# A four-layer network in one program: routing and experts joined in one block, the output projection's first input read during attention, low-rank splits moved

## The chip, the core and the metric

The kernel runs on one core of one Trainium2 chip. The metric is the device time of one execution in microseconds, lower is better. The core has five engines that run their own instruction lists side by side and wait for one another through semaphores: PE (TensorE, matmuls), DVE (VectorE), ACT (ScalarE), POOL (GpSimd) and SP (SyncE), which here only issues DMA transfers. POOL issues some too.

## What is computed

x has 32x32 tokens of 512 floats. Four layers are added onto it. The change lies in layer 1 and in the preparation of layer 2:

```python
# layer 1: attention over a paged cache, its output projection, then a mixture of 8 experts
h = attention(x, ...)                       # 32 heads of 128
h = einsum('bse,de->bsd', h, Wo)            # output projection
selected = argmax(h @ gate_w.T + gate_b)    # one expert for each token
x = x + where(selected == j, h @ expert_w[j].T + expert_b[j])
# layer 2: an adapter of rank 16 per sequence, then a dense layer with a mixed low-rank part
out = h2 @ W.T + b + einsum(h2, A, probs, B)
```

Matmuls keep nearly full fp32 accuracy by splitting each operand into a high part (rounded to a shorter float) and a low part (the rest), and adding three products: high by high, high by low, low by high (`three_passes`, L118 to L122). Every weight that comes in must so be split before PE can use it.

## The kernel before

The program is a row of phases. Each is one `nc.Block()`, in which every engine has its own list of instructions; a block ends when all engines are done with it. `run_steps` (L68) writes a loop with its first and last steps unrolled.

**Attention** (`attention_phase`, L1156) works through 32 batches of 8 key heads. ACT copies each head's output to `a_ob` (L1291); SP stores a whole batch of 512 KB to the DRAM tensor `o_scr` (`store`, L1241), and waits for all stores at the end.

**Output projection** (`output_projection`, L1469, with the general `accumulate_phase`, L691). It runs 32 steps, one per head. The weight tile of a step goes through `WeightStream`: SP loads it (L523), ACT makes the high part (L529), POOL the low part (L533), with two slots. Of the attention output, the other operand, SP reads four heads at a time, 2 MB, from `o_scr` into a ring of two (`load_extra`, L1484), DVE makes its high and low part (`wo_mh` L1492, `wo_ml` L1494), and PE does 24 matmuls per step (8 token tiles times three passes) into `wo_acc`. ACT copies the sums, tokens on the partitions, to `x_tokens` (L1500).

**Routing** (`route_phase`, L1536). SP loads four small tensors (`r_gw`, `r_gb`, `r_before`, `r_tile_no`), fills `x_slots` in DRAM with zeros, loads the operands of the folded low-rank weight (`lr_a`, `lr_fa`, `lr_wb`) and three low-rank parts (`lr_raw`), clears the semaphores of the finished phases (`sem_clear`), and waits for the scatter. PE turns `x_tokens` (L1584), ACT and DVE copy the result to `r_x_t` (L1676, L1627); then come the gate product for 512 tokens at a time (L1592), a copy (L1680) and eight small transposes (L1596). DVE then goes through a chain in which each step waits for the one before: scores, the first of the largest per token (a loop over the 8 experts, L1633 to L1636), the rank of a token within its expert (PE, L1599 and L1600), running sums over token tiles and experts in loops, `slot_of` (L1658), and last the expert of each of the 15 slot tiles (`tile_expert`, L1660 to L1663). POOL scatters the eight token tiles to `x_slots` (L1693) and then makes the low parts of the three low-rank parts (L1696), whose high parts ACT has made (L1683). PE folds layer 2's weights in two steps (L1605, then L1609 and L1611) with DVE scaling in between (`lr_mixed`); ACT and DVE split the result (L1685, L1670).

**Experts** (`expert_phase`, L1699), a block of its own. For each of 15 slot tiles SP loads 128 token rows (L1733) and the 1 MB of the tile's expert in two halves (L1738), and once the biases of all experts, spread over the partitions (2 MB, L1740). ACT makes high parts (`e_wh` L1753, `slots_hi` L1755), DVE and POOL low parts (`e_wl` L1793 and L1765, `slots_lo` L1795), PE turns tile t and then multiplies tile t-1 (`e_px` L1822, `e_py`), DVE adds the bias (`e_y` L1787) and POOL stores the rows to `y_slots` (L1771). Weights, token rows and sums have two buffers each. **Collecting** (`collect_phase`, L1831) gathers the rows back, and `low_rank_phase` follows.

## Time and profile before

| what | us |
|---|---|
| median of 3 runs (lowest, highest) | 1779.44 (1777.16, 1779.67) |
| the profiled execution | 1780.99 |
| its span in the trace | 1779.3 |
| PE busy in the span | 1614.5 (91%) |
| DVE, ACT, POOL busy | 1141.6, 873.0, 676.1 |
| mean granted PE clock, share of full | 0.957 |

The span is the time from the first to the last recorded instruction; some 1.7 us of the execution lie outside it. Times in rows are microseconds from the span's start. In a timeline a row has the start, the duration, the engine, the line of the kernel, the operation, output<-inputs with shapes, and in brackets the engine's idle time before it with what ended it. A row that ends in x8 stands for eight instructions in a row, its duration reaching from the first's start to the last's end. A row with an L number in `three_passes` or in `arithmetic` (L129, L132) is a helper's; the tile names tell the place. "SPq" is a DMA issue on SP.

### The profile page before, as it was taken

The page shows a single profiled execution, that of the slowest core. Times are in us where ns is not written, and L with a number is a line of the kernel's source. Part 1 is how long each engine was busy: PE and PEld are TensorE (multiplying, and loading weights), DVE is VectorE, ACT ScalarE, POOL GpSimd, SP SyncE. Part 2 cuts the span into 40 slices and gives each one's busy share as a digit, 9 for nine tenths or more (in the row PEclk, how much of TensorE's full clock was granted, in tenths as well). Part 3 has the DMA queues.
Part 4 walks back from the last instruction along what each step waited for, and adds up shares of the span by engine and source line. Part 5 has one row for each costly group of instructions (what it writes and reads, how often), then busy time and mean ns, then how long its engine had stood idle before and what let it go on. Part 6 is the DMA issues. An engine that isn't in the chain of part 4 may idle for free. (4 is left out here: it accounts for less than half of the span.)

```text
span 1779.3 us, 34333 instructions
## 1 busy us (share of the span) xinstructions
PE 1614.5 (91%) x9864; PEld 1409.3 (79%) x9864; DVE 1141.6 (64%) x2941; ACT 873.0 (49%) x2032; POOL 676.1 (38%) x681
## 2 busy tenths in 40 slices
PE   4899896999999799999999999996999974869988
PEld 3788675888887699999999999996788833647767
DVE  5444445998993488888888888874355533753663
ACT  2211113544553599999999999985111123521110
POOL 0122125556653245555555555552322225640000
PEclk9899997999999899999999999998999986969999
DMA  4511345344334588888888888874444267820112
GB/s 157 194 48 47 101 148 183 103 129 130 126 109 137 185 266 285 275 288 295 268 282 294 279 275 289 293 256 130 142 144 141 84 244 256 316 78 24 59 47 89
DMA packets 221250, 320.04 MB, mean 180 GB/s; under 512 B 19746, under 2 KB 163906, under 8 KB 219012
## 3 DMA queue, kind: packets, MB, share of 16 engines
q1 hardware_dynamic: 200276, 244.03, 41.8%
q0 software_dynamic: 20912, 75.25, 12.4%
q8 instruction: 32, 0.52, 0.1%
q14 instruction: 30, 0.25, 0.0%
HBM read 265.12 MB, written 54.08 MB: 179 GB/s over the span
## 5 line engine op out<-in xcount | busy, mean ns | idle before, releaser
L1267 POOL TENSOR_SCALAR a_pn<-a_pr,a_rc 128x544 f32<-128x544 f32 x256 | 196.1, 766 | 278.3 <-DVE a_rc L1391 272.7
L1449 PE MATMUL a_oo<-a_ptm,a_vb 128*128 128x128 f32 x2048 | 271.9, 276 | 4.0 <-DMA a_vb<-in_v_rows,a_vidx 2.0
L1449 PEld LDWEIGHTS a_oo<-a_ptm,a_vb 128*128 128x128 f32 x2048 | 253.7, 191 | 8.0 <-issue 5.5
L1382 DVE CUSTOM_DVE_ANT_0 a_sm<-a_sc,a_mask 128x544 f32<-128x544 f32 x256 | 185.4, 724 | 52.2 <-PE a_sc L122 46.8
L1318 ACT ACTIVATE a_pr<-a_sm,a_mx 128x544 f32<-128x544 f32 x256 | 192.2, 751 | 53.3 <-DVE a_mx L1382 50.8
L1364 DVE TENSOR_TENSOR a_kl<-a_kb,a_kh 128x544 fp32r<-128x544 f32 x256 | 186.0, 727 | 0.4 <-ACT a_kh L1301 0.4
L120 PE MATMUL a_sc<-a_kh,xh 128*128 128x256 f32 (+1 forms) x512 | 169.4, 331 | 10.1 <-DVE a_kl L1364 10.1
L120 PE MATMUL q_acc<-q_wh,xh 128*128 128x512 f32 x384 | 159.6, 416 | 9.7 <-POOL q_wl L956 9.2
L1301 ACT ACTIVATE a_kh<-a_kb 128x544 fp32r<-128x544 f32 x256 | 166.8, 652 | 0.0
L1435 PE MATMUL a_tpm<-ident_sb,a_pn 128*128 128x128 f32 x1024 | 154.2, 273 | 1.9 <-DVE a_ptn L1347 1.5
L122 PE MATMUL q_acc<-q_wh,xl 128*128 128x512 f32 x384 | 153.2, 399 | 0.0
L121 PE MATMUL q_acc<-q_wl,xh 128*128 128x512 f32 x384 | 152.5, 397 | 0.0
L1285 ACT ACTIVATE a_ptm<-a_tpm 128x512 f32<-128x512 f32 x256 | 150.3, 587 | 1.4 <-PE a_tpn L1436 1.3
L121 PE MATMUL a_sc<-a_kl,xh 128*128 128x256 f32 (+1 forms) x512 | 148.2, 289 | 0.0
L122 PE MATMUL a_sc<-a_kh,xh 128*128 128x256 f32 (+1 forms) x512 | 147.9, 289 | 0.0
L966 POOL TENSOR_TENSOR q_qr<-q_qc,q_qs 128x512 f32<-128x512 f32 x80 | 102.9, 1287 | 108.0 <-PE q_tp L1103 77.1
L1152 POOL DMA_INDIRECT a_vb<-in_v_rows,a_vidx x128 | 132.6, 1036 | 26.1 <-issue 24.3
L1435 PEld LDWEIGHTS a_tpm<-ident_sb,a_pn 128*128 128x128 f32 x1024 | 120.8, 142 | 2.3 <-issue 1.7
L120 PE MATMUL wo_acc<-slots_hi,wo_mh 128*128 128x512 f32 x256 | 102.3, 400 | 14.9 <-DVE wo_ml L1494 14.9
L120 PEld LDWEIGHTS a_sc<-a_kh,xh 128*128 128x128 f32 x512 | 97.8, 191 | 14.1 <-DVE a_kl L1364 10.9
L533 POOL TENSOR_TENSOR slots_lo<-slots_raw,slots_hi 128x512 fp32r<-128x512 f32 x32 | 50.4, 1574 | 143.1 <-ACT slots_hi L529 143.1
L121 PE MATMUL wo_acc<-slots_lo,wo_mh 128*128 128x512 f32 x256 | 102.2, 399 | 0.0
(311 smaller groups left out, 3787.1 us busy)
## 6 DMA issues: line engine op xcount, KB each, us to landing
a_kb<-in_kT_pages SPq DMA_DIRECT2D x512, 128.0 KB, 4.5
qk_scr<-q_st SPq DMA_DIRECT2D x80, 256.0 KB, 2.3
gu_raw<-in_w_gu SPq DMA_DIRECT2D x33, 512.0 KB, 4.0
a_qk<-qk_scr SPq DMA_DIRECT2D x32, 512.0 KB, 6.1
o_scr<-a_ob SPq DMA_DIRECT2D x32, 512.0 KB, 4.4
wo_o<-o_scr SPq DMA_DIRECT2D x8, 2048.0 KB, 8.5
e_raw<-in_w_e SPq DMA_DIRECT2D x30, 512.0 KB, 5.5
q_raw<-in_w_qkv SPq DMA_DIRECT2D x12, 1024.0 KB, 5.3
```

What stands on the lines that cost most here:

```text
L120: nc.tensor.matmul(out, w_hi, x_hi, start=start, stop=False)
L121: nc.tensor.matmul(out, w_hi, x_lo, start=False, stop=False)
L122: return nc.tensor.matmul(out, w_lo, x_hi, start=False, stop=stop)
L1152: self.nc.gpsimd.indirect_dma_start(self.values[s][:, j, :], None, self.d["v_rows"], bass.IndirectOffsetOnAxis(ap=self.rows[s][:, j:j + 1] ...
L1267: nc.gpsimd.tensor_scalar(pn[v][:], pr[v][:], rc[:, v:v + 1], 1.0, ALU.mult, ALU.mult).then_inc(normed, 1)
L1285: nc.scalar.activation(ptm[q][:], tpm[q % 2][:], ACT.Copy).then_inc(moved_m, 1)
L1301: nc.scalar.activation(pages(kh[v], 0, PAGES_ALL), kb[slot][:, :, h, :], ACT.Copy).then_inc(high, 1)
L1318: nc.scalar.activation(pr[v][:], sm[v][:], ACT.Exp, bias=mx[:, v:v + 1], scale=-1.0, accum_out=den[:, v:v + 1]).then_inc(exped, 1)
L1364: nc.vector.tensor_tensor(pages(kl[v], 0, PAGES_ALL), kb[slot][:, :, h, :], f32(pages(kh[v], 0, PAGES_ALL)), ALU.subtract).then_inc(low, 1)
L1382: nc.vector.tensor_tensor_reduce(out=sm[v][:], in0=sc[v][:, SCORES], in1=mask[s][:], scale=-ATT_SCALE, scalar=3e38, op0=ALU.add, op1=ALU.m ...
L1435: nc.tensor.transpose(tpm[v][:, j, :], pn[v][:, j * P:(j + 1) * P], g["ident"][:])
L1449: nc.tensor.matmul(oo[:, v, :], vb[s][:, j, h * D:(h + 1) * D], ptm[u % 4][:, j, :], start=j == 0, stop=False)
```

## The change

1. Attention's last two batches: batch 30 is stored, then batches 0 to 30 of the first four heads are read from `o_scr` into a buffer in the room of the rotary tables (`first_outputs`), while batch 31 is computed. Of batch 31 the first group of heads is copied from SBUF to SBUF, the others are stored one by one. The output projection's first ring buffer is then full at its start and has no load.
2. Output projection: after the first weight tile SP clears the old semaphores and loads the three low-rank parts. DVE splits them in five pieces after its own work of steps 2 to 6 (high and low part both on DVE).
3. Routing and experts are one block. The gate product is token-major: for each token tile four products with the turned tokens stationary and the 8 gate columns moving, between the transposes. DVE's loops over 8 experts and 8 tiles become wide operations: a product with descending numbers and a maximum for the first largest, and sums over distances 1, 2, 4 for running sums.
4. Once the tile table is known (`tiles_known`), SP loads the weights of slot tiles 0 and 1, before it waits for the scatter; then token tile 0; after `folding`, token tile 1 (its room holds `lr_a`) and the biases (in the room of `x_tokens`). Each engine's expert steps stand behind its routing and folding work in its list.
5. Buffers: `x_t`, the raw expert weights and layer 3's gate room share the room of the rotary tables; `rope` lives through the program. `y` takes the room of `lr_fa`, `zero` and `lr_a` that of the weight slots.

```diff
@@ attention_phase, SP @@
-                for s in range(2):
-                    store(B - 2 + s, s)
-                    sp.wait_ge(stored[s], 16 * (B // 2))
+                store(B - 2, 0)
+                sp.wait_ge(stored[0], 16 * (B // 2))
+                sp.wait_ge(stored[1], 16 * (B // 2 - 1))
+                first = first_outputs(g)
+                sp.dma_start(first[:, 0:B - 1, :], g["o_scr"][0:B - 1, :, 0:G].rearrange("b p r -> p b r")).then_inc(first_in, 16)
+                sp.wait_ge(o_moved, NU - HK + 1)
+                sp.dma_start(first[:, B - 1, :], ob[1][:, 0, :]).then_inc(first_in, 16)
+                for h in range(1, HK):
+                    sp.wait_ge(o_moved, NU - HK + h + 1)
+                    sp.dma_start(g["o_scr"][B - 1, :, h * G:(h + 1) * G], ob[1][:, h, :]).then_inc(stored[1], 16)
+                sp.wait_ge(first_in, 32)
+                sp.wait_ge(stored[1], 16 * (B // 2 - 1 + HK - 1))
@@ output_projection @@
-        ring = [c.sb(f"wo_o{n}", [P, B, P]) for n in range(2)]
+        ring = [first_outputs(g), c.sb("wo_o1", [P, B, P])[:]]
...
+            if isinstance(t, int) and t == 0:
+                sp.sem_clear(old_semaphores)
+                lr.load_parts(sp, d)
-            if u % REP:
+            if u % REP or early(t, 1):
                 return
...
+            if isinstance(t, int) and LR_FROM <= t < LR_FROM + len(lr.pieces):
+                lr.split_piece(dve, t - LR_FROM)
@@ LowRankWeights @@
+    def split_piece(self, dve, j):
+        n, cols = self.pieces[j]
+        if j == 0:
+            dve.wait_ge(self.part_in, 16 * len(self.PARTS))
+        self.nc.vector.tensor_copy(self.hi[n][:, cols], self.raw[n][:, cols]).then_inc(self.part_hi, 1)
+        dve.wait_ge(self.part_hi, j + 1)
+        self.nc.vector.tensor_tensor(self.lo[n][:, cols], self.raw[n][:, cols], f32(self.hi[n][:, cols]), ALU.subtract)
@@ expert_phase (routing and experts), SP @@
                 lr.load(sp, d)
-                sp.sem_clear(old_semaphores)
+                sp.wait_ge(x_zeroed, 16)
+                sp.wait_ge(tiles_known, 1)
+                for t in range(2):
+                    expert = expert_of(mybir.EngineType.SP, t)
+                    for h in range(2):
+                        weights(t, t, expert, h)
                 sp.wait_ge(scattered, 16 * TT)
+                rows(0, 0)
+                sp.wait_ge(folding, 1)
+                rows(1, 1)
+                sp.dma_start(bias, d["L1_ffn_expert_b"]....to_broadcast([P, EXPERTS * H])).then_inc(e_bias_in, 16)
+                run_steps(sp, SLOT_TILES, 2, load)
@@ PE @@
+                def gate(t):
+                    pe.wait_ge(x_odd if t % 2 else x_even, t // 2 + 1)
+                    for k in range(KT):
+                        last = nc.tensor.matmul(pz[:, t, :], x_t[:, k, t * P:(t + 1) * P], gw[:, k, :], start=k == 0, stop=k == KT - 1)
+                    return last
+                turn(0)
+                turn(1)
                 pe.wait_ge(w_in, 64)
...
+                for t in range(TT):
+                    if t + 2 < TT:
+                        turn(t + 2)
+                    last = gate(t)
                 last.then_inc(logits, 1)
@@ DVE @@
-                for j in range(E):
-                    tt(sel[:, :, j], eq[:, :, j], taken[:], ALU.is_gt)
-                    tt(taken[:], taken[:], eq[:, :, j], ALU.max)
+                tt(eq[:], eq[:], rank_e.rearrange("p (o e) -> p o e", o=1).to_broadcast([P, TT, E]), ALU.mult)
+                chain(nc.vector.reduce_max(mx[:], eq[:], AX_X))
+                tt(sel[:], eq[:], mx[:].rearrange("p (t o) -> p t o", o=1).to_broadcast([P, TT, E]), ALU.is_equal)
...
-                for t in range(1, TT):
-                    tt(place[:, t, :], place[:, t - 1, :], p_rank[:, 1, t - 1, :], ALU.add)
+                chain(nc.vector.tensor_copy(run_t[0][:, PAD:, :], p_rank[:, 1]))
+                for j, by in enumerate((1, 2, 4)):
+                    src, dst = run_t[j % 2], run_t[1 - j % 2]
+                    tt(dst[:, PAD:, :], src[:, PAD:, :], src[:, PAD - by:PAD - by + TT, :], ALU.add)
...
-                for e in range(E):
-                    chain(nc.vector.scalar_tensor_tensor(tile_e[:], tile_no[:], start[:, e + 1:e + 2], tile_e[:], ALU.is_ge, ALU.add))
+                tt(past[:], tile_no[...].to_broadcast([P, SLOT_TILES, E]), ends, ALU.is_ge)
+                chain(nc.vector.reduce_sum(tile_e[:], past[:], AX_X))
...
+                dve.sem_inc(tiles_known, 1)
@@ ACT: the expert high parts follow this @@
                 act.wait_ge(folding, 1)
                 nc.scalar.activation(lr.fold_hi[:], p_fold[:], ACT.Copy).then_inc(fold_hi, 1)
+                run_steps(act, SLOT_TILES, 2, high_parts)
@@ POOL: the expert low parts follow the scatter @@
-                for n in range(len(lr.PARTS)):
-                    pool.wait_ge(part_hi, n + 1)
-                    nc.gpsimd.tensor_tensor(lr.lo[n][:], lr.raw[n][:], f32(lr.hi[n][:]), ALU.subtract).then_inc(part_lo, 1)
+                run_steps(pool, SLOT_TILES, 2, low_part)
```

## Rows read from the trace of the kernel before

**Rows 1.** Table of stretches: busy us of each engine, granted clock, DMA share, GB/s

```profile
1233.30:1247.80 14.50, 0.00 (x0) 0.00 (x0) 2.00 (x3) 1.26 (x2) 1.94 (x2) 0.54 0.75 236
1247.80:1430.80 183.00, 181.84 (x768) 145.85 (x768) 83.62 (x62) 23.12 (x34) 48.44 (x31) 0.99 0.41 122
1431.00:1477.00 46.00, 25.02 (x88) 12.70 (x88) 14.49 (x65) 8.61 (x10) 18.60 (x12) 0.74 0.62 236
...
1477.00:1550.00 73.00, 51.34 (x219) 39.52 (x220) 44.90 (x55) 37.49 (x43) 38.92 (x41) 0.84 0.94 338
```

**Rows 2.** Timeline of the seam before the projection: start us, us, engine line op [idle]

```profile
1233.01 0.28 ACT L1291 ACTIVATE a_ob<-a_oo 128x128 f32<-128x128 f32 x1 [1.53 <-PE a_oo L1450]
...
1236.76 0.35 SPq L523 DMA_DIRECT2D slots_raw<-in_w_o  x1
...
1239.69 0.63 ACT L529 ACTIVATE slots_hi<-slots_raw 128x512 fp32r<-128x512 f32 x1 [6.40 <-DMA slots_raw<-in_w_o]
1240.40 1.26 POOL L533 TENSOR_TENSOR slots_lo<-slots_raw,slots_hi 128x512 fp32r<-128x512 f32 x1 [13.37 <-ACT slots_hi L529]
...
1246.41 0.63 ACT L529 ACTIVATE slots_hi<-slots_raw 128x512 fp32r<-128x512 f32 x1 [6.09 <-DMA slots_raw<-in_w_o]
...
1247.86 0.77 PE L120 MATMUL wo_acc<-slots_hi,wo_mh 128*128 128x512 f32 x1 [14.88 <-DVE wo_ml L1494]
```

**Rows 3.** Output projection: DVE's timeline at tile 4, and from the waits

```profile
1267.49 1.81 DVE L1492 CAST wo_mh<-wo_o 128x1024 fp32r<-128x1024 f32 x1 [4.48 <-DMA wo_o<-o_scr]
1269.33 1.23 DVE L1494 TENSOR_TENSOR wo_ml<-wo_o,wo_mh 128x1024 fp32r<-128x1024 f32 x1
...
PE wo_acc L120 <- DVE wo_ml L1494: 14.9, 1, 14.9
```

**Rows 4.** Timeline of routing, PE and DVE

```profile
1444.17 0.66 PE L1596 MATMUL r_pz<-ident_sb,r_z_t 8*128 8x8 f32 x8 [0.68 <-ACT r_z_t L1680]
...
1450.39 1.34 DVE L129 TENSOR_TENSOR r_place<-r_place,r_rank 128x8 f32<-128x8 f32 x7 [0.82 <-PE r_rank L1600]
...
1451.84 3.78 PE L1605 MATMUL r_fold<-lr_a,lr_fa 128*128 128x128 f32 x16 [1.56 <-DMA lr_wb<-in_w_wb]
...
1455.16 0.17 DVE L1658 CAST slot_of<-r_slot 128x8 int32<-128x8 f32 x1
...
1458.85 5.85 PE L1609 MATMUL r_fold<-lr_wb,lr_a 128*128 128x512 f32 x8 [3.22 <-DVEq L1668]
...
1464.53 1.88 PE L1611 MATMUL r_fold<-lr_wb,lr_mixed 128*128 128x512 f32 x4
```

**Rows 5.** DMA issues of routing: KB each, median us to landing

```profile
x_slots<-r_zero SPq DMA_DIRECT2D x1, 3840.0 KB, 13.5
...
x_slots<-x_tokens,slot_of POOLq DMA_INDIRECT x8, 2.7
...
r_tile_no<-in_tile_no SPq DMA_DIRECT2D x1, 7.5 KB, 2.0
```

**Rows 6.** Timeline of POOL and SP at the end of routing

```profile
1442.38 1.21 SPq L1529 DMA_DIRECT2D lr_raw_w_wb<-in_w_wb  x1
...
1464.68 0.97 POOL L1693 DMA_INDIRECT x_slots<-x_tokens,slot_of  x1 [0.30 <-issue]
...
1469.20 6.65 POOL L1696 TENSOR_TENSOR lr_lo_w_wb<-lr_raw_w_wb,lr_hi_w_wb 128x3072 fp32r<-128x3072 f32 x1
1477.14 0.33 SPq L1733 DMA_DIRECT2D slots_raw<-x_slots  x1
```

**Rows 7.** Expert stage, PE's timeline: first transposes and first product

```profile
1479.91 1.12 PE L1822 MATMUL e_px<-ident_sb,slots_raw 128*128 128x128 f32 x4 [13.50 <-DMA slots_raw<-x_slots]
...
1492.50 0.78 PE L120 MATMUL e_py<-e_wh,slots_hi 128*128 128x512 f32 x1
```

**Rows 8.** Table of stretches within routing

```profile
1446.50:1451.00 4.50, 1.12 (x4) 0.93 (x4) 2.84 (x20) 0.00 (x0) 0.00 (x0) 0.50 1.00 421
...
1463.50:1466.50 3.00, 2.91 (x7) 0.95 (x5) 0.00 (x0) 0.05 (x1) 2.67 (x3) 1.00 0.53 216
```

More of the change, by code:

```diff
@@ L1513, in __init__, with stage @@
         self.fold_hi, self.fold_lo = kept.sb("lr_fold_hi", [P, H], F32R), kept.sb("lr_fold_lo", [P, H], F32R)
-    def stage(self, c):
-        self.a = c.sb("lr_a", [P, KT, P])
+    def stage(self, c, slots):
+        self.a = slots.raw[1].rearrange("p (k c) -> p k c", k=KT)
         self.fa = c.sb("lr_fa", [P, KT, 2 * P])
@@ L1557, in route_phase, with expert_of @@
         p_fold = c.ps("r_fold", [P, H])
+        W = KT * H
+        PIECES = [slice(h * W // 2, (h + 1) * W // 2) for h in range(2)]
+        CUT = W // 8
+        room = g["rope"][:].rearrange("p c a t d -> p (c a t d)")
+        raw = [room[:, n * W:(n + 1) * W] for n in range(2)]
+        wh, wl = ([c.sb(f"e_w{x}{n}", [P, W], F32R) for n in range(2)] for x in ("h", "l"))
+        zero = slots.raw[0]
+        bias = xt[:].rearrange("p t f -> p (t f)")
+        y = [lr.fa[:].rearrange("p k c -> p (k c)")[:, n * H:(n + 1) * H] for n in range(2)]
+        xh, xl = ([part[n].rearrange("p (k s) -> p k s", k=KT) for n in range(2)] for part in (slots.hi, slots.lo))
+        py = [c.ps(f"e_py{n}", [P, H]) for n in range(2)]
+        tiles_known = c.sem("route_tiles_known")
+        e_w_in = [[c.sem(f"expert_w_in{n}_{h}") for h in range(2)] for n in range(2)]
+        e_x_in, e_stored = ([c.sem(f"expert_{x}{n}") for n in range(2)] for x in ("x_in", "stored"))
+        e_bias_in, e_gate, e_w_hi, e_w_lo, e_w_lo_g, e_turned, e_x_hi, e_x_lo, e_done, e_y_done = (
+            c.sem(f"expert_{n}") for n in ("bias_in", "gate", "w_hi", "w_lo", "w_lo_gpsimd", "turned", "x_hi", "x_lo", "done", "y_done"))
+        def expert_of(engine, t):
+            return nc.values_load_multi_w_load_instructions(
+                tile_expert[0:1, at(t)], engines=[engine], min_val=0, max_val=EXPERTS - 1,
+                skip_runtime_bounds_check_because="a tile's expert is clamped to the last one")[1][0]
         w_in, link, logits, chosen, ranked, placed, scattered, zero_set, x_zeroed = (
             c.sem(f"route_{n}") for n in ("w_in", "chain", "logits", "chosen", "ranked", "placed", "scattered", "zero_set", "x_zeroed"))
-        turned, x_even, x_odd, products, moved = (c.sem(f"route_{n}") for n in ("turned", "x_even", "x_odd", "products", "moved"))
-        part_hi, part_lo, mixing, weighted, folding, fold_hi, fold_lo = (
-            c.sem(f"route_{n}") for n in ("part_hi", "part_lo", "mixing", "weighted", "folding", "fold_hi", "fold_lo"))
+        turned, x_even, x_odd = (c.sem(f"route_{n}") for n in ("turned", "x_even", "x_odd"))
+        mixing, weighted, folding, fold_hi, fold_lo = (
+            c.sem(f"route_{n}") for n in ("mixing", "weighted", "folding", "fold_hi", "fold_lo"))
         with nc.Block() as block:
@@ L1624, in _ @@
                 chain(nc.vector.memset(ones[:], 1.0))
+                for n in range(2):
+                    chain(nc.vector.memset(run_t[n][:, 0:PAD, :], 0.0))
+                    chain(nc.vector.memset(run_e[n][:, 0:PAD], 0.0))
                 for t in range(1, TT, 2):
@@ L1654, in _ @@
+                for j, by in enumerate((1, 2, 4)):
+                    src, dst = run_e[j % 2], run_e[1 - j % 2]
+                    tt(dst[:, PAD:], src[:, PAD:], src[:, PAD - by:PAD - by + E], ALU.add)
+                start = run_e[1][:, PAD - 1:]
+                tt(place[:], total[:, PAD - 1:PAD - 1 + TT, :], p_rank[:, 0], ALU.add)
                 first = start[:, 0:E].rearrange("p (o e) -> p o e", o=1).to_broadcast([P, TT, E])
```

275 lines of the change are left out of this document (116 added, 159 removed).

## The prediction

> **What bounds the kernel now.** I read the table of stretches first, to see which stages leave the engines idle, then the timelines of the two seams that the diff touches, then the waits and the DMA of the stages behind them. [Rows 1] show four stretches. For 14.5 us between attention and output projection PE does nothing. The output projection itself is PE for 181.84 of 183.0 us. In routing PE works 25 of 46 us, DVE 14.5 and ACT 8.6: nothing is full, so the stretch is a chain of latencies. In the expert stage the DMA engines are 94% busy at 338 GB/s while no compute engine passes 70%, so bytes set its pace. Only the first and third stretch, and the bytes of the fourth, can give time; the PE-bound second one can only lose some.
>
> **Part A, the seam before the output projection.** The last output tile is copied at 1233.01+0.28=1233.3, then stored. SP's next transfer goes out at 1236.76, after store and block end. Then two chains run: the first weight tile (ACT from 1239.69, POOL to 1241.66) and the 2 MB read of attention output, which DVE splits. PE starts at 1247.86, released by DVE's low part [rows 2]. The change reads 31 of 32 batches during the last batch (no DMA was moving then, the engines of attention don't touch them) and the last batch per head, so DVE has its input when the block opens. What is late next is the weight tile. The final store is 64 KB instead of 512 KB; I take 0.5 us off it (bounds 0 and 1). Weight tile 0 is then ready at 1241.66-0.5=1241.15, PE starts at 1241.25: **6.6 us** won (6.1 to 7.1).
>
> Is weight tile 1 in time? It is now queued behind 2.36 MB of low-rank parts; before, it was behind 2.1 MB and 0.26 MB and reached ACT 9.65 us after SP's first issue (1246.41-1236.76) [rows 2]. Nearly the same bytes give 1245.9, plus ACT 0.63 and POOL 1.26 to 1.72: ready at 1248.2. PE needs it when tile 0 is done: of 24 matmuls the first eight go at half clock (1.2 GHz, 0.43 us apart), the rest at 0.234, 7.3 us in all, thus 1248.5. Just covered; bound 0 to 1 us lost. The clearing of the old semaphores now also stands in front of it on SP. No row shows its cost: before, SP was free behind its last low-rank issue, 1442.38+1.21=1443.6, until POOL ended the block's work at 1469.20+6.65=1475.85 [rows 6], so the trace allows 0 to 32 us. I take 0, since it is one instruction and the SP rows nearest to it cost 0.3 to 0.6 us [rows 2, 6], and keep the upper end for the rivals.
>
> The splits moved to DVE come in five pieces, for tiles 2 to 6: at most 0.69+1.22=1.95 us each beside DVE's own 1.95 to 3.05 per tile, in a PE period of 5.62 us. The tightest is tile 4, whose input lands late: DVE begins it at 1267.49 and is done at 1270.56, while PE wants it at 1247.86+7.3+3x5.62=1272.0 [rows 3]. Its own split comes after, and delays tile 5 by some 0.6 us, which has 2.5 us of room. PE waited for DVE once in the whole stage, for the first tile [rows 3]. Cost 0; without this cover 1 to 2 us.
>
> **Part B, routing.** Scatter side. The gate by token-major products: PE turns two tiles, waits for the fourth small load (issued 1432.35, landing 2.0, so 1434.4 [rows 5]), then 24 transposes at 0.134 (3.2 us) and 32 products of two instructions each. Their nearest row is the eight 8-wide transposes, 0.066 apart [rows 4]: 4.2 us; the upper bound is 0.11 (7.0 us), half the 0.22 that the fold's products take at half clock. Logits at 1441.9 (up to 1444.7) instead of 1444.17+0.66=1444.83. DVE's selection: 17 small steps (3.5 us) become three wide ones (0.78), 2.6 us less. Place and slots took 1450.39 to 1455.33, 4.94 us [rows 4]; now 13 steps at 0.2 to 0.26 make 3.5. Together the slots are known at 1455.3-2.9-2.6-1.4=1448.4. The zero fill landed at 1432.82+13.5=1446.3 and does not hold them back [rows 5]. Eight scatters end 1464.68+0.97+2.7-1455.6=12.8 us after they start [rows 5, 6], so at 1461.5 (up to 1465), and rows of tile 0 are there 2.8 us later (1477.14 to 1479.91 [rows 6, 7]), 1464.3.
>
> Fold side. PE computes the folded low-rank weight in the same queue, ahead of every expert matmul; ACT's next instruction is the fold's high part, ahead of every expert split; and SP waits for the fold before it reads token tile 1, since that goes over the fold's operand. So the diff's first splits don't run during the scatter: the loads do, the splits wait for the fold. The fold began at 1451.84, when lr_wb landed behind the 3.8 MB zero fill; both orders are kept. It took 3.78 us, then waited 3.22 for DVE, which was at the tile table, then 7.56 us [rows 4]. DVE is now free, so of the gap some 1.0 is left: 1451.84+3.78+1.0+7.56=1464.2. The last part ran at half clock until shortly before 1463.5 [rows 8]; with the shorter gap it may rise earlier, by at most 2 us of gain. I take 1463.5 (1462.3 to 1465). Both sides meet: shorter routing alone would be hidden by the fold.
>
> What goes: POOL's three low parts, 1465.7 to 1475.85, and the block end, after which SP read the first tile at 1477.14 [rows 6]. SP's read of token tile 1 now goes out at 1463.6: **13.5 us** earlier.
>
> **Part C, experts.** From 1477.14 on the DMA queue never ran dry. 24.7 MB passed in the 73 us to 1550 (338 GB/s), when ACT takes up the last weights [rows 1]. Now token tile 0 and two weight sets, 0.26+2x1.05=2.36 MB, are there before: 2.36/0.338=**7.0 us** less. The bias (2.1 MB) still comes, landing about 1472.5; DVE waits for it in its own order, but tile 2's weights behind it land only near 1477. Ends of this estimate: 5.9 us at 400 GB/s, 10 us if the first tiles' products rather than bytes set the pace. Later stages read the same data, and the moved buffers cost nothing.
>
> Weights and scatter now share the DMA engines for 10 us. Scatter alone moves 2.1 MB in that time, some 200 GB/s, and the busiest stretch here shows over 420 [rows 8]; so I charge 0, bounds 0 and 1.6 us. The Trainium skill, DMA: Bandwidth & Descriptors (Queues, rings and completion order), says that each DMA engine goes round its queues packet by packet. By it half of the engines' time would be the scatter's, which is its need, and the sum would stay; drained in order of arrival, the scatter would end 1.6 us later. No row here has both at once.
>
> **Sum.** 6.6+13.5+7.0=27.1 us. The profiled execution took 1780.99 (span 1779.3), so 1753.9 of its kind; the median of the runs is 1.55 lower, so **1752.4**. Its own range, from the bounds above, is 1749 to 1756.
>
> **Rivals.**
> 1. Scatter side late, 0.18. PE's 2.2 us wait for the small loads lets the clock fall: after the logits it was at half from 1446.5 on, 1.7 us after PE's last matmul [rows 4, 8]. Gate at half clock and wide instruction spacing, plus DMA shared with weights: slots 3 us later, token tile 0 near 1467. Against: before, PE stood 1.4 us ahead of routing and kept its clock. Gain 23.5, time 1756.
> 2. Weight tile 1 late, 0.13. The clear, at a few us, and the parts' transfer push it past 1248.5; PE stalls 3 to 5 us. For: only 0.3 us of slack. Gain 23, time 1756.5; up to 1760 with rival 1.
> 3. More than bytes, 0.13. With two tiles in hand the start of the stage is not paid again: token tile 1 lands at 1463.6+2.8=1466.4, PE turns it (1.1) and the low part follows, so the first product is at 1468.5 instead of 1492.5 [rows 7]: 24 instead of 20.5. Gain 30.6, time 1749. Against: 94% DMA share.
> 4. Given back, 0.02. Bytes ahead of the stage only move the DMA limit, and PE stalls in projection: within 0.2%.
> 5. Slower, 0.03. The clear takes over 27 us of the 32 that the trace could have hidden. It is ahead of weight tile 1 now and every us beyond 0.3 stalls PE; at 32 us the time is 1784. The loss decides from 27.4 us on. For it: nothing visible. Against: one instruction.
>
> The forecast itself has 0.51. **Chances:** 0.2% (3.6 us, about what a measurement of this kernel can tell from no change) is passed by the forecast and rivals 1 to 3: faster 0.95, same 0.02, slower 0.03. The range 1747 to 1760 takes in rivals 1 to 3.
>
> **What would show it.** PE's first wo_acc matmul about 8 us after the last a_ob copy, released by POOL's low part, not DVE. The next tile without a gap. No POOL work after the scatter until the expert low parts. SP's second x_slots read released by the fold within 1 us of tile 0's landing. ACT's first e_wh right behind lr_fold_hi. Expert stage from that read to last e_wh in about 66 us. Wrong would be: a gap of PE after its first 24 projection matmuls, PEclk at half in the gate, token tile 0 over 2 us behind the fold, or an expert stage that keeps its 73 us.

## The result and the profile after

The changed kernel takes **1762.93 us** (median of 4 runs, 1761.89 to 1767.06) against 1779.56 us (4 runs, 1777.16 to 1780.74) on the same chip: ratio 0.9913, 95% interval 0.9893 to 0.9932. It is faster by 16.6 us, where 27.1 were forecast, and slower than the upper end of the range, 1760. The profiled execution took 1761.89 us, its span 1760.1.

The table of stretches of the changed kernel (columns as in [rows 1]):

```profile
1229.50:1236.70 7.20, 0.00 (x0) 0.00 (x0) 3.75 (x4) 0.63 (x1) 1.58 (x1) 0.67 0.52 163
1236.70:1242.00 5.30, 5.24 (x12) 4.13 (x13) 0.00 (x0) 0.00 (x0) 0.01 (x1) 0.50 0.95 374
1242.00:1420.60 178.60, 177.40 (x757) 142.36 (x755) 92.10 (x70) 23.75 (x35) 49.38 (x31) 1.00 0.44 126
1420.80:1464.90 44.10, 30.98 (x128) 26.19 (x128) 12.11 (x39) 4.87 (x7) 11.23 (x11) 0.60 0.67 240
1464.90:1532.20 67.30, 51.06 (x222) 38.78 (x223) 44.42 (x54) 35.24 (x41) 36.27 (x39) 0.93 0.93 338
```

Against [rows 1], the seam has halved (7.2 us without PE instead of 14.5) and the expert stage is 5.7 us shorter at the same 338 GB/s. Routing is the stretch that hardly moved: 44.1 us instead of 46, with a granted clock of 0.60 instead of 0.74 and PE busy for 31 us instead of 25.

The seam before the projection, timeline of the changed kernel:

```profile
1229.17 0.28 ACT L1301 ACTIVATE a_ob<-a_oo 128x128 f32<-128x128 f32 x1 [1.53 <-PE a_oo L1460]
...
1231.73 0.35 SPq L523 DMA_DIRECT2D slots_raw<-in_w_o  x1
...
1232.38 0.34 SPq L1560 DMA_DIRECT2D lr_raw_w_b<-in_w_b  x1
...
1234.40 0.63 ACT L529 ACTIVATE slots_hi<-slots_raw 128x512 fp32r<-128x512 f32 x1 [4.96 <-DMA slots_raw<-in_w_o]
1235.12 1.59 POOL L533 TENSOR_TENSOR slots_lo<-slots_raw,slots_hi 128x512 fp32r<-128x512 f32 x1 [11.93 <-ACT slots_hi L529]
...
1236.76 0.80 PE L120 MATMUL wo_acc<-slots_hi,wo_mh 128*128 128x512 f32 x1 [7.63 <-POOL slots_lo L533]
...
1242.63 0.63 ACT L529 ACTIVATE slots_hi<-slots_raw 128x512 fp32r<-128x512 f32 x1 [7.60 <-DMA slots_raw<-in_w_o]
1243.34 1.30 POOL L533 TENSOR_TENSOR slots_lo<-slots_raw,slots_hi 128x512 fp32r<-128x512 f32 x1 [6.63 <-ACT slots_hi L529]
```

From the end of the last attention copy (1229.45) to PE's first matmul are 7.3 us, before 14.6 [rows 2], and the releaser is POOL's low part, as forecast. The clearing of the semaphores stands between SP's issues of 1231.73 and 1232.38: 0.35 us of the 0.65 are the issue itself, so the clear took 0.3 us at most. Weight tile 1 is split by 1244.64, 0.3 us before PE comes to it (1244.93). PE never waited again in the projection: its list of waits holds that one entry of 7.6 us. But 12 matmuls ran at half clock, where 8 were forecast, and from first projection matmul to first routing transpose it is 184.0 us instead of 183.2.

Routing begins, for every count below, with the first transpose. In the kernel before it and DVE's first step on the logits stood at:

```profile
1431.07 1.07 PE L1584 MATMUL r_px<-ident_sb,x_tokens 128*128 128x128 f32 x8 [1.37 <-PEq L711]
...
1444.86 0.22 DVE L129 TENSOR_TENSOR r_z<-r_pz,r_gb 128x64 f32<-128x64 f32 x1 [7.61 <-PE r_pz L1596]
```

The timeline of the changed kernel, engines mixed, in order of time:

```profile
1420.77 1.06 PE L1679 MATMUL r_px<-ident_sb,x_tokens 128*128 128x128 f32 x8 [1.36 <-PEq L711]
1424.12 1.11 PE L1679 MATMUL r_px<-ident_sb,x_tokens 128*128 128x128 f32 x4 [2.29 <-DMA r_tile_no<-in_tile_no]
1425.03 1.71 PE L1685 MATMUL r_pz<-r_gw,rope 128*128 128x8 f32 x8
...
1437.30 5.13 PE L1685 MATMUL r_pz<-r_gw,rope 128*128 128x8 f32 x24
1442.46 0.23 DVE L129 TENSOR_TENSOR r_z<-r_pz,r_gb 128x64 f32<-128x64 f32 x1 [4.23 <-PE r_pz L1685]
...
1448.54 0.17 DVE L1787 CAST slot_of<-r_slot 128x8 int32<-128x8 f32 x1
1448.99 1.09 POOL L1851 DMA_INDIRECT x_slots<-x_tokens,slot_of  x1 [27.74 <-DVE slot_of L1787]
...
1450.23 2.29 SPq L1642 DMA_DIRECT2D rope<-in_w_e  x4
...
1455.73 1.88 PE L1709 MATMUL r_fold<-lr_wb,lr_mixed 128*128 128x512 f32 x4
1457.65 0.60 ACT L1832 ACTIVATE lr_fold_hi<-r_fold 128x512 fp32r<-128x512 f32 x1 [21.97 <-PE r_fold L1709]
1458.05 0.97 POOL L1851 DMA_INDIRECT x_slots<-x_tokens,slot_of  x1 [0.30 <-issue]
1458.14 1.99 ACT L1839 ACTIVATE e_wh<-rope 128x1024 fp32r<-128x1024 f32 x2
...
1464.59 0.81 SPq L1645 DMA_DIRECT2D slots_raw<-x_slots  x2
...
1469.78 0.80 PE L120 MATMUL e_py<-e_wh,slots_hi 128*128 128x512 f32 x1 [0.56 <-DVE slots_lo L1819]
```

Table of stretches within that routing, and below it two lines of its DMA issues (window 1420 to 1480):

```profile
1420.70:1422.50 1.80, 1.06 (x8) 0.86 (x8) 1.01 (x6) 0.60 (x1) 0.53 (x1) 1.00 0.07 10
1422.50:1424.00 1.50, 0.00 (x0) 0.00 (x0) 0.14 (x1) 0.00 (x0) 0.00 (x0) 0.71 0.63 165
1424.00:1442.50 18.50, 18.30 (x88) 18.21 (x88) 2.11 (x4) 1.79 (x3) 0.00 (x0) 0.50 0.90 332
...
1456.00:1460.00 4.00, 1.61 (x4) 0.38 (x2) 1.47 (x2) 2.35 (x3) 3.13 (x4) 1.00 1.02 417
```

```profile
rope<-in_w_e SPq DMA_DIRECT2D x8, 512.0 KB, 8.7
...
x_slots<-x_tokens,slot_of POOLq DMA_INDIRECT x8, 7.1
```

Three things are to be seen. PE waits 2.29 us for the fourth small load, and the granted clock drops from 1.00 to 0.50 in that wait. The 88 gate instructions behind it keep PE busy for 18.3 of 18.5 us and the clock stays at 0.50 all the way: logits reach DVE 21.7 us after routing's first transpose, where it was 13.8 before (1444.86-1431.07) and 10.8 in the forecast. And the scatter, now with four weight loads beside it, takes 7.1 us from issue to landing instead of 2.7 [rows 5]: SP reads token tile 0 15.6 us after the first scatter. The fold, done at 1457.6, is not what SP waits for.

**The balance of the two profiled executions.** Untouched stages ahead of the seam end 3.8 us earlier in this one (1229.45 against 1233.29) and those behind the experts take 1.2 us less; no cause is claimed for either. In the thirteen profiled executions with any part of the change that first point lies anywhere from 1229.0 to 1232.2; of the kernel before there is one. Part A, from there to routing's first transpose, 197.8 to 191.3: **6.5 us** (7.3 less 0.8). Part B, from that transpose to SP's read of token tile 1, 46.1 to 44.2 (1465.0-1420.77; the row of 1464.59 holds both reads; before, it is the stage's first read, 1477.14): **1.8 us**. Part C, from that read to ACT's last expert split, 73.1 to 67.2: **5.9 us**. Its ends are, before and after:

```profile
1550.20 1.06 ACT L1753 ACTIVATE e_wh<-e_raw 128x1024 fp32r<-128x1024 f32 x1 [0.81 <-DMA e_raw<-in_w_e]
```

```profile
1532.21 1.06 ACT L1839 ACTIVATE e_wh<-rope 128x1024 fp32r<-128x1024 f32 x1 [1.26 <-DMA rope<-in_w_e]
```

The three parts make 14.2, and with the 5.0 of the untouched stages 19.2, the difference of the spans; the medians differ by 16.6.

### The profile page after: what moved, and what is told of

Same layout as the page of the kernel before. It is cut to its first block and busy times, and to the rows that moved or that the text cites. A ratio compares the mean times of both kernels' runs of the same rounds, so it can differ in the third digit from the quotient of the medians.

```text
span 1760.1 us, 34382 instructions
## 1 busy us (share of the span) xinstructions
PE 1616.0 (92%) x9904; PEld 1418.7 (81%) x9904; DVE 1148.3 (65%) x2923; ACT 867.1 (49%) x2027; POOL 666.7 (38%) x678
## 5 line engine op out<-in xcount | busy, mean ns | idle before, releaser
L120 PEld LDWEIGHTS a_sc<-a_kh,xh 128*128 128x128 f32 x512 | 98.1, 192 | 14.0 <-DVE a_kl L1374 10.9
L122 PE MATMUL wo_acc<-slots_hi,wo_ml 128*128 128x512 f32 x256 | 102.5, 400 | 0.0
```

What stands on the lines that cost most here:

```text
L120: nc.tensor.matmul(out, w_hi, x_hi, start=start, stop=False)
L122: return nc.tensor.matmul(out, w_lo, x_hi, start=False, stop=stop)
```

## The experiments

Each ran beside the kernel before, whose median was 1779.33, 1779.49 and 1779.11 us on the three occasions, so variants are compared through it. The intervals reach some 3 to 4 us to either side; where less is at stake only the traces, one execution each, can tell. "Start" is routing's first transpose, "read" SP's first read of scattered token rows. The edits are to the changed kernel where nothing else is said.

### e1: the old gate back

```diff
-                    for t in range(TT): ... turn(t + 2) ... gate(t)
+                for t in range(TT):
+                    turn(t)
+                pe.wait_ge(w_in, 64)
+                for half in range(2):
+                    ...
+                        last = nc.tensor.matmul(py[half][0:E, :], gw[:, k, :], x_t[:, k, cols], ...)
+                pe.wait_ge(moved, 2)
+                ... eight transposes of z_t, as before
```

> The changed kernel with the gate product as before (gate weights stationary, 512 tokens moving, a copy by ACT, eight small transposes); all else as changed. Theory A (the token-major gate in its new place, at half clock, is what routing lost): the stretch from the first r_px transpose to the first step of DVE on the logits was 21.7 us in the changed kernel and 13.8 before; it is 13.5 to 14 again, the scatter starts 8 us earlier, then the fold is late, and SP's read of token tile 1 comes 8 to 10 us earlier. Time 1753 to 1755.5 against 1762.9. Theory B (the scatter beside the expert weights, 7.1 us from issue to landing instead of 2.7, sets the start of the experts whatever the gate does): at most 3 us won, 1760 or more.

Measured: 1755.09 us (1754.44 to 1757.51), ratio 0.9866, interval 0.9849 to 0.9883. Start to logits 13.75 us, start to read 35.05 instead of 43.8, from these rows:

```profile
1422.70 1.06 PE L1680 MATMUL r_px<-ident_sb,x_tokens 128*128 128x128 f32 x8 [1.37 <-PEq L711]
```

```profile
1457.75 0.81 SPq L1646 DMA_DIRECT2D slots_raw<-x_slots  x2
```

The old gate took back 8.7 us of the scatter side, so the gate's new form, in the place where it stood, was the loss, not the merged block.

### e2: all turns first, then the token-major gate

```diff
-                turn(0)
-                turn(1)
+                for t in range(TT):
+                    turn(t)
                 pe.wait_ge(w_in, 64)
                 for t in range(TT):
-                    if t + 2 < TT:
-                        turn(t + 2)
                     last = gate(t)
```

> The changed kernel with all eight token tiles turned before PE waits for the small loads, then the 32 token-major gate products in a row. Theory A1 (the clock fell in PE's 2.3 us wait for the small loads and the gate only suffers from that): PE has no such wait, the transposes take 5.5 us as before, the granted clock stays at 1.0, the 64 gate instructions are 0.107 us apart, 6.9 us, logits 12.5 us after the first transpose instead of 21.7; time about 1755. Theory A2 (the gate products do not hold the clock even when PE comes to them without a gap): the granted clock falls to 0.5 within the gate, whose instructions then stand 0.21 apart; logits 15 to 18 us after the first transpose; time 1757 to 1760.

Measured: 1757.19 us (1755.54 to 1758.89), ratio 0.9873, interval 0.9856 to 0.9889. The transposes cover the wait. The clock held 1.00 for six us, 0.92 over the next three, and 0.50 from there to the end of the gate. The 64 gate instructions took 10.75 us without a gap. Start to read 37.3 us.

### e3: the small loads during the projection

```diff
+            if isinstance(t, int) and t == 6:
+                load_small(sp, d, small)
...
-                sp.dma_start(gw[:], d["w1_gate"]).then_inc(w_in, 16)
-                ... the other three
```

> The changed kernel with the four small loads issued in the output projection, in step 6; order of PE unchanged (transposes and gate products mixed). The wait that let the clock fall is gone. Theory A1: clock 1.0 through the gate, 24 transposes at 0.134 and 64 instructions at 0.107, logits 11.5 us after the first transpose, time about 1754 with the fold late next. Theory A2: the clock falls during the mixed stretch although PE never waits, logits at 14 us or more, time 1757 or more. If only the wait itself counts (2.3 us) and the clock is half anyway: 1760.5.

Measured: 1756.68 us (1752.30 to 1759.54), ratio 0.9878, interval 0.9861 to 0.9896. Start to read 33.9 us. Two stretches and the gate's last products:

```profile
1427.40:1430.40 3.00, 3.00 (x30) 3.00 (x30) 1.13 (x2) 0.60 (x1) 0.00 (x0) 1.00 1.04 384
1430.40:1433.40 3.00, 3.00 (x17) 3.00 (x16) 0.21 (x1) 0.00 (x0) 0.00 (x0) 0.51 1.03 324
```

```profile
1425.87 0.96 PE L1695 MATMUL r_pz<-r_gw,rope 128*128 128x8 f32 x8
1426.68 0.63 PE L1689 MATMUL r_px<-ident_sb,x_tokens 128*128 128x128 f32 x4
1427.15 0.96 PE L1695 MATMUL r_pz<-r_gw,rope 128*128 128x8 f32 x8
...
1429.71 4.42 PE L1695 MATMUL r_pz<-r_gw,rope 128*128 128x8 f32 x24
```

At full clock eight product instructions (two make one product) take 0.81 us (1426.68-1425.87) and four transposes 0.47, so 0.101 and 0.118 for one; in the changed kernel eight product instructions took 1.57 (1426.60-1425.03). The clock still fell, 9 us after the start, in a PE without a gap: 30 instructions in one stretch, 17 in the next. The profiled execution was this kernel's fastest, 4.4 us below its median, so its numbers are on the favourable side.

### e12: the wait filled with work

```diff
                 turn(0)
                 turn(1)
+                for n in range(3):
+                    nc.tensor.matmul(p_fold[:], g["ident"][:], xt[:, n, :], start=True, stop=True)
                 pe.wait_ge(w_in, 64)
```

> The changed kernel with three 512-column products on PE, whose result nothing reads, in the place of its 2.2 us wait for the small loads (2.6 us of work at full clock). Theory (the wait alone took the clock in the gate): the granted clock stays at 1.00 through the filler and for as long as it did in e3, where it fell 9 us after the start; logits 13 to 15 us after the first transpose instead of 21.7, and a time of 1756 to 1758. Rival (the small instructions take it, whatever stood ahead): the clock falls within 3 us of the filler's end and the logits come after 18 us or more, time 1760 to 1763.

Measured: 1759.24 us (1753.70 to 1760.12), ratio 0.9879, interval 0.9859 to 0.9899. The stretches, and PE's timeline:

```profile
1423.00:1426.00 3.00, 3.00 (x13) 1.51 (x11) 0.69 (x1) 0.25 (x1) 0.00 (x0) 1.00 0.60 188
...
1429.00:1432.00 3.00, 3.00 (x30) 3.00 (x31) 0.69 (x1) 0.87 (x2) 0.00 (x0) 1.00 1.03 380
1432.00:1435.00 3.00, 3.00 (x24) 3.00 (x23) 0.69 (x1) 0.00 (x0) 0.00 (x0) 0.79 1.03 337
```

```profile
1422.89 2.74 PE L1691 MATMUL r_fold<-x_tokens,ident_sb 128*128 128x512 f32 x6
...
1437.79 0.69 PE L1699 MATMUL r_rank<-r_sel,r_before 128*128 128x64 f32 x2 [1.66 <-DVEq L1766]
```

The products and transposes are the changed kernel's, the small loads come when they came, and only the idle time is gone. The clock stayed at 1.00 until past 1432, and the rank's matmul came 15.8 us after the start instead of 23.3. In the three runs that have the wait (the changed kernel, e4, e5) the gate is at half clock from its first product; in no run without it. So the wait took the clock there. It is not all of the loss: the logits came 14.2 us after the start, 7.5 earlier than in the changed kernel, of 9.0 that the clock cost it, since the clock still fell late in the gate. The read came 35.2 us after the start, 8.6 us earlier than in the changed kernel; the time won is less (3.7 us in the medians, 6 by the ratios), as the stage behind it took 81.6 us to the first gather of results, against 78.9. Of these 2.7 us 1.6 lie behind ACT's last expert split. There PE waited 1.82 us for the last tile's low part, where it waited 1.06 in the changed kernel, and then ran most of that tile's twelve matmuls at half clock, 0.43 us apart instead of 0.23:

```profile
1528.69 0.50 PE L120 MATMUL e_py<-e_wh,slots_hi 128*128 128x512 f32 x1 [1.82 <-DVE slots_lo L1821]
...
1529.62 0.63 PE L120 MATMUL e_py<-e_wh,slots_hi 128*128 128x512 f32 x1
```

The other 1.1 us, between the read and that split, stay open.

### e7: old gate and early loads together

The edits of the first and the third experiment at once.

> Both repairs together: the four small loads go out during the projection (as in e3) and the gate is the kernel before's, two halves of 512 columns with the copy and eight small transposes (as in e1). In e1 logits came 13.75 us after the first transpose, of it 0.6 waiting at most for a load; in e3 about 12.7. Theory (what the change lost is the clock in the gate, and it is recovered once): logits 13 to 13.7 us after the start, no gain over e1 or e3 beyond 1 us, so 1754 to 1757; the fold starts at the landing of lr_wb or right after the rank. Rival (the two repairs add): logits at 11 us or less and a time under 1752.

Measured: 1756.04 us (1755.00 to 1757.41), ratio 0.9871, interval 0.9855 to 0.9888; start to read 35.2 us. The repairs don't add: both give back the same clock. In the traces the token-major gate, with its clock kept for 9 us, is 1.3 us ahead of the old one (33.9), but that is e3's fastest execution; the medians show no difference.

### e6: the old selection loops

The third experiment's kernel, with the 16 small steps of before:

```diff
-                tt(eq[:], eq[:], rank_e..., ALU.mult)
-                chain(nc.vector.reduce_max(mx[:], eq[:], AX_X))
-                tt(sel[:], eq[:], mx[:]..., ALU.is_equal)
+                chain(nc.vector.memset(mx[:], 0.0))
+                for j in range(E):
+                    tt(sel[:, :, j], eq[:, :, j], mx[:], ALU.is_gt)
+                    tt(mx[:], mx[:], eq[:, :, j], ALU.max)
```

> The variant e3 (small loads during the projection) with the kernel before's selection: 16 small DVE steps and a memset in place of three wide ones. In e3 the fold is done at 1450.96 and tile 0's rows are read at 1455.33, so the scatter side has 4.4 us of excess. Theory (the scatter side alone sets the read): the selection takes 2.6 to 2.8 us longer and every later step, the read of tile 1 among them, moves by as much: projection start to that read 36.9 to 37.1 us instead of 34.3, time 1756.7 + 2.7 = 1759.4. Rival (the fold or bytes set it): the read moves by under 1 us or the time stays at 1756.7.

Measured: 1759.03 us (1754.11 to 1761.15), ratio 0.9892, interval 0.9875 to 0.9908. From the logits to the rank's matmul it is 4.29 us instead of 1.63, so the loops cost 2.66. Start to read 36.35 us, 2.45 more; the medians differ by 2.35, which alone would be within the noise. The shorter loops are worth what the prediction gave them (2.6), and they count, since the scatter side decides and the fold doesn't.

### e4: the weights behind the scatter

```diff
-                for t in range(2): ... weights(t, t, expert, h)
                 sp.wait_ge(scattered, 16 * TT)
                 rows(0, 0)
+                for t in range(2): ... weights(t, t, expert, h)
```

> The changed kernel with the weights of slot tiles 0 and 1 read after the scatter has landed and behind token tile 0. If the weights hold the scatter up: a scatter lands 2.7 us after its issue again instead of 7.1, and token tile 0 is read 2.5 to 3 us earlier; the 2.1 MB come back into the stage at 338 GB/s, 6.2 us; net 3 to 4 us slower, 1766. If the two don't disturb each other, the landing stays at 7 us and it is 6 us slower, 1769. If the early weights were worth nothing, 1760, faster.

Measured: 1763.87 us (1763.22 to 1769.97), ratio 0.9924, interval 0.9901 to 0.9948. Timeline of its POOL and SP, and its scatter's DMA line:

```profile
1450.38 1.09 POOL L1851 DMA_INDIRECT x_slots<-x_tokens,slot_of  x1 [27.72 <-DVE slot_of L1787]
...
1462.20 0.33 SPq L1645 DMA_DIRECT2D slots_raw<-x_slots  x1
```

```profile
x_slots<-x_tokens,slot_of POOLq DMA_INDIRECT x8, 2.7
```

Alone, the scatter lands in 2.7 us and the read follows 11.8 us after its start: the weights cost it 3.8 us. In the ten other runs that load both weight sets beside the scatter the read follows 14.6 to 15.4 us after its start, so 2.7 to 3.6 us are the usual price and 3.8 its upper end. Yet the time is within the noise of the changed kernel's: from the read of token tile 0 to ACT's last expert split it took 72.0 us instead of 67.6, as the bytes not loaded then are loaded later. Loading early was worth hardly more than the delay it caused.

### e5: Part A undone

```diff
+                for s in range(2):
+                    store(B - 2 + s, s)
+                    sp.wait_ge(stored[s], 16 * (B // 2))
-                store(B - 2, 0) ... first_in ... per-head stores
...
-            if isinstance(t, int) and t == 0:
-                sp.sem_clear(old_semaphores)
+            if isinstance(t, int) and t == 1:
                 lr.load_parts(sp, d)
+            if isinstance(t, int) and t == 2:
+                sp.sem_clear(old_semaphores)
```

> The changed kernel with Part A alone undone: attention stores its last batch whole and ends, the projection's block reads its first ring slot itself, behind weight tile 0 and ahead of weight tile 1, the low-rank parts and the clearing of the semaphores. The traces gave 7.3 us between the last attention output and PE's first projection matmul (14.57 before, 7.3 after), and 0.8 us given back because the projection's first matmuls then ran 3 more at half clock. Theory (the seams add up): the gap is 14 to 15 us again, the projection takes 181.5 us again, and the time is 1762.9 + 7.3 - 0.8 = 1769.4 us. Rival (the low-rank parts and the splits on DVE also cost something that the early input hides): over 1771. Rival (the bytes set the end, and the seam is given back in the expert stage): within 2 us of 1762.9.

Measured: 1768.84 us (1767.39 to 1770.06), ratio 0.9942, interval 0.9926 to 0.9959. The last attention copy and PE's first projection matmul, timeline:

```profile
1229.00 0.28 ACT L1291 ACTIVATE a_ob<-a_oo 128x128 f32<-128x128 f32 x1 [1.53 <-PE a_oo L1450]
...
1245.05 0.76 PE L120 MATMUL wo_acc<-slots_hi,wo_mh 128*128 128x512 f32 x1 [16.08 <-DVE wo_ml L1507]
```

The gap is 15.8 us, 1.2 more than in the kernel before, so the edit undoes a little more than was done; the projection takes 183.3 us, start to read 42.9. The medians lose 5.9 us. The seams add within the noise, and Part A was worth about what was forecast.

### e8: the zero fill out of routing

On top of old gate and early loads, the 3.8 MB zero fill goes out in 15 pieces during the projection:

```diff
+            if not isinstance(t, int) and u in ZERO_STEPS:
+                sp.dma_start(x_slots[bass.ds(i * 5 * P + (j - 5) * P, P), :], zero_room).then_inc(x_zeroed, 16)
...
-                sp.dma_start(x_slots.rearrange("(j p) f -> p j f", p=P), zero...).then_inc(x_zeroed, 16)
```

> As e7, and the zero fill of the token slots (3.8 MB) is taken out of the routing stretch: 15 pieces of 256 KB during the projection, from a zero tile that DVE sets there; the memset on POOL goes. The fold's operand then lands some 9 us earlier, so the fold runs ahead of or right behind the rank, and the scatter has only the weights beside it. Theory (DMA bytes set the pace from routing to the end of the experts, and the bytes taken out lay in a stretch that had DMA to spare: it was empty for 7 us before the scatter): fold done 5 to 8 us earlier and nothing else moves: within 1 us of e7. Rival (the fold and the fill hold the scatter side through PE or the queue): the read of token tile 1 comes 2 us or more earlier and so does the end. Rival (the pieces delay the projection's weight tiles): the projection takes longer than 182.2 us and the time is over e7.

Measured: 1756.92 us (1756.62 to 1763.73), ratio 0.9889, interval 0.9868 to 0.9909; start to read 34.6 us (e7: 35.2), fold done 29.8 us after the start (32.0), so 2.2 us earlier and not the 5 to 8 expected. No gain is to be seen in the time: the bytes ahead of the scatter were free.

### e9: the bias out of the expert stage

On top of that, the experts' bias gets room of its own and is loaded at the head of the block; the split weights move into the attention input's tensors:

```diff
-        wh, wl = ([c.sb(f"e_w{x}{n}", [P, W], F32R) for n in range(2)] for x in ("h", "l"))
+        wh, wl = ([g[x][:].rearrange("p t f -> p (t f)")[:, n * W:(n + 1) * W] for n in range(2)] for x in ("xh", "xl"))
-        bias = xt[:].rearrange("p t f -> p (t f)")
+        bias = c.sb("e_bias", [P, E * H])[:]
...
                 lr.load(sp, d)
+                sp.dma_start(bias, ...).then_inc(e_bias_in, 16)
```

> As e8, and the experts' bias (2.1 MB) goes into room of its own at the head of the block, behind the fold's operands, while the DMA engines have little to do; the high and low parts of the experts' weights move into the attention input's two tensors, which nothing reads there, to make that room. In e8 nothing was gained by 3.8 MB taken from the routing stretch, while from the read of token tile 0 on the engines carried about 340 GB/s. Theory (bytes set the pace of the expert stage and of nothing ahead of it): 2.1 MB out of that stage are 2.1/0.34 = 6.2 us, so about 1750.7 us, and DVE's wait for the bias at the first e_y is gone. Rival (with the scatter beside it, the first tiles' products set the start, and PE or the splits the rest): 1753 to 1756. Rival (nothing): 1756.9.

Measured: **1752.42 us** (1750.66 to 1753.91), ratio 0.9845, interval 0.9828 to 0.9861: the lowest median, 4.5 us below the kernel without this edit and 10.5 below the changed kernel; e10 and e11 are within the noise of it. ACT's last expert split, first without and then with it:

```profile
1524.92 1.06 ACT L1857 ACTIVATE e_wh<-rope 128x1024 fp32r<-128x1024 f32 x1 [1.05 <-DMA rope<-in_w_e]
```

```profile
1523.69 1.06 ACT L1858 ACTIVATE xh<-rope 128x1024 fp32r<-128x1024 f32 x1 [1.62 <-DMA rope<-in_w_e]
```

The reads were at 1456.37 and 1459.87, so the stage took 68.6 and 63.8 us: 4.7 us for 2.1 MB that were to give 6.2 at 0.34 MB per us. Of the 4.7, 1.1 are given back ahead of it: the read came 35.7 us after the start instead of 34.6. Bytes of this stage count, those of routing hardly.

### e10: the same with the zero fill left in routing

The third experiment's kernel with the bias early.

> As e3 (small loads during the projection, token-major gate), with the bias early as in e9 but with the zero fill left in routing. Ahead of the weights are then 3.8 + 2.3 + 2.1 = 8.2 MB from the start of routing on: at 0.42 MB per us 19.5 us, at 0.34 24 us, while e3's scatter starts 19.3 us after routing does. Theory (bytes): the transfers run on into the scatter by 0 to 5 us, so of the 6.2 us that the bias is worth 1 to 6 are kept: 1751 to 1756. Rival (bytes ahead of the stage come free): the time is that of e9 or below.

Measured: 1753.49 us (1749.14 to 1756.12), ratio 0.9849, interval 0.9830 to 0.9868. Start to read 37.7 us, 3.8 more than in e3. Of these 3.5 are there at the rank's matmul already (17.8 us after the start instead of 14.4), as the clock fell 5 us after the start and not 9; the 2.1 MB themselves delayed the scatter little. By the medians the simpler edit keeps nearly all of the gain of e9. The two traces don't show it: from the start to ACT's last expert split it is 102.1 us here and 101.7 in e3, since the 3.5 us that the stage won are those that the clock took. They are an execution of 1754.2 against e3's fastest.

### e11: one tile's weights beside the scatter

```diff
-                for t in range(2): ... weights(t, t, ...)
+                for h in range(2): weights(0, 0, experts[0], h)
                 sp.wait_ge(scattered, 16 * TT)
                 rows(0, 0)
+                for h in range(2): weights(1, 1, experts[1], h)
```

> As e9, with the weights of tile 0 alone issued before the scatter is awaited, those of tile 1 behind the read of token tile 0. In e4 none went beside the scatter and tile 0's rows were read 11.8 us after its start, against 15.6 with both. Theory (scatter and weights share bytes): the read comes 13.5 to 14 us after the scatter's start, and since DMA has the same bytes to carry the end moves by under 1.5 us either way. Rival (the first product is what counts): 2 us or more faster than e9.

Measured: 1752.54 us (1751.95 to 1753.44), ratio 0.9848, interval 0.9832 to 0.9865. The scatter lands in 5.1 us and the read comes 12.8 us after its start, somewhat earlier than expected; the end doesn't move. How the DMA time is shared there changes the order in which bytes come, not when the last comes.

## Why the prediction was wrong

**The step that failed is the scatter side of Part B.** It forecast token tile 0's read 30.4 us after the start (1461.5-1431.07); it came after 43.8.

- The gate. "24 transposes at 0.134 (3.2 us) and 32 products of two instructions each" at 0.066 made 7.4 us; it took 18.3. Of the 10.9 us too little, 1.9 are the size of the product: 0.101 for an instruction at full clock, as the third experiment shows (24 by 0.118 and 64 by 0.101 are 9.3 us). The nearest row, eight small transposes, was taken where the upper bound, 0.11, was nearly right. The other 9.0 us are the clock, which fell in the wait that the forecast had timed rightly (3.33 us from the start to the loads' landing; 3.35 measured). Rival 1 named this mechanism and charged 3 us for it, with the scatter's delay in it: it did not double the whole gate. The filler shows the wait to be the cause of 7.5 of the 9.0; without the wait the clock fell later in the gate, for a reason that stays open.
- The shared DMA, "I charge 0, bounds 0 and 1.6 us". It cost 2.8 us against the forecast's 13.1 from known slots to read, 3.8 against the run with the weights behind. The two differ by 1.0 since the forecast's scatter alone was that much too long: it added the 2.7 us to the end of the last issue (0.97), and e4 shows them to count from its start (1459.44+2.7 is 1462.1, the read went out at 1462.20). The mistake was to set the scatter's mean rate against the peak of the engines: an indirect write that landed in 2.7 us alone takes 7.1 when 2.1 MB are queued beside it, and the last landing is what SP waits for.
- The Trainium skill, DMA: Bandwidth & Descriptors (Queues, rings and completion order), has each engine go round its queues packet by packet, and the prediction took from it that half of the engines' time would be enough. The trace doesn't bear this out: a landing took 7.1 us with four loads beside it, 5.1 with two, 2.7 with none. The upper bound of 1.6 us, for arrival order, was passed too.
- DVE's chain from logits to slots: 6.5 forecast, 6.25 measured, and the selection loops by themselves 2.66 for 2.6 (the prediction's own 3.5 less 0.78 is 2.7).
- The fold. "Both sides meet" fell with the rest: it ended at 1457.6, 36.8 us after the start (32.4 forecast), behind a rank that came late, and still 7 us ahead of the read. ACT's first expert split right behind it came as forecast, at 1458.14.

With 13.4 us lost there, less the 2.1 that the fold side would have cost anyway and with SP's second issue 0.4 us behind the first, Part B gave 1.8 instead of 13.5. Two of the signs that the prediction had named for being wrong are there: half clock in the gate, and token tile 0 more than 2 us behind the fold.

**Part A** was forecast at 6.6: the seam gave 7.3, and 0.8 went to the projection, whose first 12 matmuls instead of 8 ran at half clock, so 6.5 net; undoing it cost 5.9 in the medians. Rivals 2 and 5 fall: the clear took at most 0.3 us, tile 1 was in time. **Part C** was forecast at 7.0, with ends 5.9 and 10: 5.9 by the trace. But in e4, with the weights behind the scatter, the time was the same within the noise: what the early loads gave this stage they took from the scatter, and the forecast had written the one without the other. Rival 3, more than bytes, asked for 10 here and falls; rival 4, nothing gained, is excluded by the interval.

Some of the 16.6 us may be luck: by the traces the three parts make 14.2, and whatever else there is lies in stages that the change doesn't touch.

## What to carry to other kernels

A short wait ahead of a run of small products can cost much more than the wait: here 2.3 us of it put all 88 instructions behind it at half clock, while the 1.4 us that stood ahead of routing in every run did not. Price such a run at half clock when PE waits ahead of it, and move the load, or the work, so that it doesn't. A transfer that is put beside a latency-bound one is not free because the sum of the rates fits; price it by the last landing. And in a stage set by bytes, look for bytes to take out of it: 2.1 MB moved ahead of the expert stage shortened it by 4.7 us, while 3.8 MB taken out of the stretch before it gave nothing.

## What the runs showed of the hardware

The granted clock fell from 1.00 to 0.50 in a wait of 2.29 us, preceded by 1.36 us of idle time and eight transposes, and 18.3 us of unbroken small products and transposes did not bring it back; it was 0.65 between 1449 and 1456, in the fold, and 1.00 from there to 1460. In e4 and e5, which have the same wait, the gate ran at 0.50 from its first product too. Without the wait it fell as well, but later and at no fixed place: some 5 us after the start in e10, 9 in e2, e3 and e6, 12 in e12, each time in the middle of such instructions. With the old gate, whose products have 512 moving columns, it was 1.00 all through the gate (e1, e7). e3 and e10 have the same gate, so part of what separates their reads is this. Why it falls there was not tried. The Trainium skill, TensorE: Matmul & The Clock Gate (Part 1: The HAM clock gate (the "warmup" mystery)), ties the granted clock to how busy PE has been. If that is taken as the profile's busy column, the trace of e3 doesn't agree: 3.00 of 3.00 us in the stretch before the fall and in the one after.

Product instructions with a 128x128 load and 8 moving columns came 0.10 us apart at full clock and 0.20 at half, while small transposes with an 8x128 load came 0.066 apart, at a granted clock of 1.00 [rows 4].

With the same four loads queued beside it, the scatter's eight indirect writes of 256 KB landed in 7.1 us (median) instead of 2.7. In the changed kernel the DMA engines were full from 1454 to 1462.5 (share 1.01 in the last 2.5 us of that), and 2.1 us more passed, at a share of 0.17, until SP's read at 1464.59: the last landing came well behind the bulk of the bytes.
